# The FFN of a core's first batch, moved into the drain of the first attention

## The chip, the cores and the metric

The kernel is one program for 8 cores of one Trainium2 chip, with no communication between them. Each core gets the same weights and all 32 batches, rotated so that its own 4 batches come first, and writes the outputs of those 4. The metric is the time of one execution on the slowest core, in microseconds.

## The reference

Two layers, each of an attention and an FFN, on x of 32 batches of 128 rows by 1024, all in float32. Cut to what matters here:

```python
# layer 0 attention: linear attention with 8 heads of 64, over each batch's 1024 columns; x1 = x + out / norm * g * sqrt(128)
# layer 0 FFN, on h = layernorm(x1) of a batch:
query = h @ Wq.T                                   # 64 wide
scores = (query @ Wr.T) @ (aux_keys @ Wr.T).T / sqrt(48) + log_rel     # 256 slots
top 8 slots; attn = query . key / sqrt(64) + log_rel; w = softmax(attn)
aux_out = (w @ aux_values) @ Wvd.T @ Wvu.T         # 64, then 1024 wide
norm_var = log1p(var(h)) / (mean(log1p(var(h))) + 1e-6)   # mean over ALL 32 batches
learned = gelu(h @ Wu1.T + bu1) @ Wu2.T + bu2      # 256 wide
u = clip(norm_var * 0.5 + sigmoid(learned) * 2.5, 0, 5)
gate = sigmoid(gate_w1 * clip((u - 0.5) / 1.5, 0, 1) + gate_bias); 0 below 0.05
x2 = x1 + h + gate * aux_out
# layer 1: attention with 32 heads of 32 (8 for keys and values) on layernorm(x2), keys and values from ctx; then a sign-weight FFN
```

The mean over all batches makes every core compute x1 of all 32 batches. Only the gate depends on it; the rest of the FFN needs one batch's rows alone.

## The kernel before

Three programs follow each other on a core, each a block of five engine queues with a barrier at its end: `layer0_attention` (to 1064.6 us), `layer0_ffn_layer1_heads` (to about 1283) and `layer1_out_and_ffn`. Products that need precision are made of three float32r products of a high and a low part (`product`, L89 to L91): a weight or activation is "split" by a rounded copy on ScalarE ("high") and a subtraction on DVE or POOL ("low").

**The attention** has a hand-written order. Each engine's program is a list of steps; a table `AT` gives each step's time in ticks (32 to a batch), and the engine issues them in the order of `u`, steps of all batches merged. At equal ticks the repeated steps come before the single ones. `issue_once(u, LAST, ...)` places the single steps of the last batch's stretch: the products of the core's own keys and values for layer 1 (`make_own_kv` 0 to 3, L518, 24 products each), the tables of slot routes and values (`make_routes`, `make_slot_values`, `make_route`), their copies on ScalarE and the stores on SP (`store_own_kv`, L362). In the drain (no next batch is in flight) TensorE's order is: the last queries turned, own_kv0 and own_kv1 among them, `make_out` 0 and 1 of batch 31, own_kv2, `sum_squares` (L571), own_kv3, `spread_norms` (L578), routes, slot values, route. SP waits there in order: `store_own_kv` b waits for `copy_own_kv` b on ScalarE. PSUM is `k_bank`, `q_wide`, `qT_and_c` and two `o_bank`; own_kv 0 and 1 and the slot tables use `k_bank`.

**The second program** goes in turns: turn n works on batch n's attention, n+1's query and key projections (`qk`), n+2's FFN (`ffn`) and n+3's normalization (`first`), each cut into ten steps `s`. It starts with turn -2, in which only the FFN of batch 0 and the start of batch 1 are done, beside the splits of the 1024 x 1024 query weight. Ahead of that it does in order: SP loads bu1, Wu2 and three single numbers, then x1 of batch 0, 8 tiles of Wq, keys and values of batches 0 and 1 (L1043 to L1059); ScalarE splits `uq_raw`, the joined weights of Wu1 and Wq (L1312); `row_moments` (L835) makes each row's layernorm scale and shift, and 0.5 norm_var from the mean over all batches. The FFN of a batch is, by engine:

- ScalarE `make_h` (L1318), TensorE `turn_h` into the 1024-wide PSUM tile `b_wide`, `high_h`, `low_h`; `up_and_query` (L1148, 24 products of 320 columns)
- `copy_query`, `turn_query`, `copy_queryT`, `score_slots` (L1160), then `pick` on DVE (L1558), `exp_picked`, `turn_picked`, `copy_picked`, `mix_values`, `copy_mix`, `up_values` (L1179)
- beside them `add_bu1`, `gelu`, `tanh_z`, `learn`; and the gate: `tanh_learned`, `uncertainty`, tanh (L1361), `gates`
- `add_ffn` (L1613) makes x2, `row_stats`, POOL's `row_scale` and `make_h2` (L1369) the input of the projections, which `turn_h2` (L1187) turns.

In turn -2 the splits of Wq (`high_wq`, L1314, on ScalarE and `low_wq`, L1507, on DVE) stand at the end of each step `s`, behind that step's FFN work; `make_h2` of batch 0 is at the end of ScalarE's turn. `make_q` of batch 0 comes in turn -1.

## Time and profile before

| what | time |
|---|---|
| runs shown | 1401.78, 1404.36, 1589.52 us (median 1404.36) |
| profiled execution | 1401.48 us, its span 1399.7 us (core 4; cores 1388.8 to 1399.7) |
| TensorE busy | 1284.0 us, 92% of the span |
| DVE, ScalarE, POOL busy | 1153.0, 942.0, 990.5 us |
| mean granted clock of TensorE, core 4 | 0.962 |
| first instruction of the second program | 1064.63 us |
| stores of own keys and values, to landing | median 2.0 us, the last issued at 1062.12 |

The profile is of one execution on its slowest core. Times are in us from the start of the span unless they are marked ns. PE is TensorE's matmul and PEld its weight load (they overlap), DVE VectorE, ACT ScalarE, POOL GpSimd, SP the engine that issues DMAs. PEclk is the granted TensorE clock, 1.00 for 2.4 GHz and 0.50 for 1.2 GHz. L1144 is a line of the kernel. The first program's tiles are named a_, the second's b_, the third's c_.

### The profile page before, as it was taken

How to read it: one execution, taken by the hardware profiler on the slowest of the kernel's cores; microseconds unless marked ns; L12 is line 12 of the kernel's file. 1: busy time of each engine (PE TensorE's matmuls, PEld its weight loads, DVE VectorE, ACT ScalarE, POOL GpSimd, SP SyncE). 2: the span in 40 equal slices, each digit the busy share in tenths (PEclk: the TensorE clock that was granted, in tenths of full speed). 3: DMA queues.
4: the chain of work that ended last, by engine and by line, in shares of the span. 5: the costliest groups of instructions: out<-in, count | busy, mean ns of one | idle time of the engine just before them, and what ended most of it. 6: DMA issues, size and time to landing. Idle time of an engine off the chain costs nothing. (4 is left out here: it accounts for less than half of the span.)

```text
span 1399.7 us, 19396 instructions; the slowest of 8 cores (1388.8 to 1399.7 us)
## 1 busy us (share of the span) xinstructions
PE 1284.0 (92%) x6442; PEld 957.8 (68%) x6442; DVE 1153.0 (82%) x1573; ACT 942.0 (67%) x1561; POOL 990.5 (71%) x771
## 2 busy tenths in 40 slices
PE   4899999999999999999999999999895588983898
PEld 2577777777777777777777777777674466651686
DVE  4899999999999999999999999999732678983612
ACT  4587787878878878787787878877642446654410
POOL 2589999899999999999999899998852213232210
PEclk9999999999999999999999999999996699996999
DMA  4766566655545565555455555547514201054020
GB/s 128 143 142 145 151 144 129 128 113 126 130 106 106 125 129 124 106 137 120 106 111 130 128 115 121 136 91 174 101 53 134 85 30 37 25 179 181 0 75 30
DMA packets 166183, 156.57 MB, mean 112 GB/s; under 512 B 11842, under 2 KB 145796, under 8 KB 164804
## 3 DMA queue, kind: packets, MB, share of 16 engines
q1 hardware_dynamic: 166084, 155.33, 46.6%
q8 instruction: 52, 0.85, 0.3%
q14 instruction: 47, 0.39, 0.1%
HBM read 78.74 MB, written 9.44 MB: 63 GB/s over the span
## 5 line engine op out<-in xcount | busy, mean ns | idle before, releaser
L435 POOL TENSOR_TENSOR a_q_T_lo<-a_q_T_raw,a_q_T_hi 128x512 fp32r<-128x512 f32 x256 | 328.9, 1285 | 60.9 <-ACT a_q_T_raw L675 60.9
L507 PE MATMUL a_qT_and_c<-a_k_expT,a_ctxT 128*128 128x512 f32 x512 | 266.8, 603 | 4.9 <-issue 4.2
L427 POOL TENSOR_TENSOR a_q_sm<-a_q_sm,a_q_inv 128x1024 f32<-128x1024 f32 x128 | 246.3, 1924 | 8.0 <-DVE a_q_inv L790 8.0
L674 ACT CAST a_q_T_hi<-a_qT_and_c 128x512 fp32r<-128x512 f32 x256 | 149.8, 585 | 99.1 <-PE a_qT_and_c L515 96.2
L660 ACT ACTIVATE a_k_exp<-a_k_bank,a_k_neg 128x1024 f32<-128x1024 f32 x126 | 141.2, 1121 | 46.7 <-DVE a_k_neg L766 46.6
L515 PEld LDWEIGHTS a_qT_and_c<-a_ident,a_q_sm 128*128 128x128 f32 x1024 | 125.6, 143 | 67.4 <-issue 59.0
L766 DVE TENSOR_REDUCE a_k_neg<-a_k_bank 128x1 f32<-128x1024 f32 x126 | 150.2, 1192 | 19.9 <-PE a_k_bank L91 19.9
L786 DVE TENSOR_REDUCE a_q_sum<-a_q_sm 128x16 f32<-128x1024 f32 x128 | 153.7, 1201 | 13.4 <-ACT a_q_sm L665 13.4
L780 DVE TENSOR_TENSOR a_q_sm<-a_q_wide,a_q_neg 128x1024 f32<-128x1024 f32 x128 | 156.7, 1224 | 4.4
L777 DVE TENSOR_REDUCE a_q_neg<-a_q_wide 128x16 f32<-128x1024 f32 x128 | 150.6, 1176 | 10.5 <-PE a_q_wide L91 10.5
L515 PE MATMUL a_qT_and_c<-a_ident,a_q_sm 128*128 128x128 f32 x1024 | 155.4, 274 | 2.0 <-ACT a_q_T_raw L675 2.0
L772 DVE STREAM_TRANSPOSE a_k_blocks<-a_k_exp 128x1024 f32<-128x1024 f32 x128 | 154.7, 1227 | 0.2
L89 PE MATMUL a_k_bank<-a_ctx_hi,a_wkT_hi 128*128 128x512 f32 x252 | 131.0, 520 | 24.1 <-ACT a_k_exp L660 13.1
L675 ACT COPY a_q_T_raw<-a_qT_and_c 128x512 f32<-128x512 f32 x256 | 152.5, 596 | 0.0
L665 ACT ACTIVATE a_q_sm<-a_q_sm 128x1024 f32<-128x1024 f32 x128 | 136.3, 1065 | 5.0 <-DVE a_q_sm L780 5.0
L89 PE MATMUL a_q_wide<-a_wqT_hi,a_xn_hl_hi 128*128 128x512 f32 x256 | 112.0, 438 | 0.7 <-DVE a_q_sm L780 0.7
L507 PEld LDWEIGHTS a_qT_and_c<-a_k_expT,a_ctxT 128*128 128x128 f32 x512 | 89.8, 191 | 24.3 <-issue 11.1
L90 PE MATMUL a_q_wide<-a_wqT_lo,a_xn_hl_hi 128*128 128x512 f32 x256 | 101.6, 397 | 0.0
L91 PE MATMUL a_q_wide<-a_wqT_hi,a_xn_hl_lo 128*128 128x512 f32 x256 | 101.3, 396 | 0.0
L91 PE MATMUL a_k_bank<-a_ctx_hi,a_wkT_lo 128*128 128x512 f32 x252 | 101.2, 402 | 0.0
L91 PE MATMUL a_o_bank<-a_q_T_hi,a_mix_hl_lo 128*128 128x512 f32 x256 | 100.7, 393 | 0.0
L90 PE MATMUL a_k_bank<-a_ctx_lo,a_wkT_hi 128*128 128x512 f32 x252 | 100.6, 399 | 0.0
(274 smaller groups left out, 2899.7 us busy)
## 6 DMA issues: line engine op xcount, KB each, us to landing
a_k_expT<-a_k_blocks SPq DMA_DIRECT2D x512, 128.0 KB, 3.2
a_ctx_raw<-in_ctx_dram SPq DMA_DIRECT2D x32, 512.0 KB, 7.7
a_x<-in_x_dram SPq DMA_DIRECT2D x32, 512.0 KB, 6.8
a_ctxT<-in_ctx_T_dram SPq DMA_DIRECT2D x32, 512.0 KB, 5.0
b_wq_raw<-in_L_xattn_Wq_dram SPq DMA_DIRECT2D x8, 512.0 KB, 11.4
wo_raw<-in_L_xattn_Wo_dram SPq DMA_DIRECT2D x4, 1024.0 KB, 11.2
sign_raw<-in_L_ffn_sign_dram SPq DMA_DIRECT2D x4, 1024.0 KB, 20.7
x_scratch<-a_o SPq DMA_DIRECT2D x4, 512.0 KB, 2.6
```

The source lines that it names most:

```text
L89: nc.tensor.matmul(out, lhs[0], rhs[0], start=first, stop=False)
L90: nc.tensor.matmul(out, lhs[0], rhs[1], start=False, stop=False)
L91: return nc.tensor.matmul(out, lhs[1], rhs[0], start=False, stop=last)
L427: nc.gpsimd.tensor_tensor(sm, sm, q_inv[n % 2][:, :].unsqueeze(2).to_broadcast([P, 2 * H0, D0]), ALU.mult).then_inc(q_normed, 1)
L435: nc.gpsimd.tensor_tensor(lo, raw, hi.bitcast(F32), ALU.subtract).then_inc(q_low, 1)
L507: nc.tensor.matmul(c_bank[:, :], ctxT[i % 2][:, m], k_expT[i % 2][:, m], start=(m == 0), stop=(m == KT - 1)).then_inc(c_step, 1)
L515: mm = nc.tensor.transpose(qT_bank[:, t * P:(t + 1) * P], q_sm[s // 2 % NPAIR][:, at:at + P], ident[:, :])
L675: nc.scalar.copy(raw, qT_bank[:, :]).then_inc(q_stored, 1)
L772: nc.vector.transpose(k_blocks[i % 2][:, :, t], k_exp[t % NKE][:, :].rearrange("p (b n) -> p b n", n=QUAD)).then_inc(k_turned, 1)
L777: nc.vector.tensor_reduce(q_neg[n % 2][:, :], qv, AX.X, ALU.max, negate=True).then_inc(q_maxed, 1)
L780: nc.vector.tensor_tensor(q_sm[n % NPAIR][:, :].rearrange("p (h d) -> p h d", d=D0), qv, q_neg[n % 2][:, :].unsqueeze(2).to_broadcast([P, ...
L786: nc.vector.tensor_reduce(q_sum[n % 2][:, :], q_sm[n % NPAIR][:, :].rearrange("p (h d) -> p h d", d=D0), AX.X, ALU.add).then_inc(q_summed, 1)
```

## The change

The FFN steps become functions outside the programs (`ffn_on_pe`, `ffn_on_act`, `ffn_on_dve`, `ffn_on_pool`), made from an object `Ffn` that holds their tiles and semaphores; both programs call them. In the first program the tiles lie beneath attention tiles that are free by then: x1 of batch 0 in `x2`, the third x buffer (batch 30's), h in `o0`, its turned parts in `xn_hl0`, their sum in the raw part of `xn_hl1`, and the 1024-wide PSUM tile is `k_bank`. The second program keeps those addresses free (`kept`) and goes on with the same tiles.

All of batch 0's FFN up to `up_values` and `learn` is done in the first program, in the order of the new `AT`. All four own_kv products use `q_wide`, the routes `qT_bank` and the slot values `c_bank`. uq is split there in two halves; the scales and shifts of the own rows are made there. In the second program's turn -2 only the gate of batch 0, `add_ffn` and `row_stats` are left, with the start of batch 1, which its x1 load now opens; Wq's 8 tiles signal in pairs.

TensorE's order behind `make_out` of batch 31 becomes: routes, slot values, route, `sum_squares`, own_kv2, turn_first, spread_norms 0 and 1, up_first, own_kv3, turn_first_query, score_first, turn_first_picked, mix_first, up_first_values. SP's: store_own_kv0, load_first_small, store_own_kv1, load_first_x, store_own_kv2, store_own_kv3. ScalarE's: take_out0, high_uq1, copy_own_kv0, take_out1, scale_keys, copy_routes, copy_slot_values, scale_route, copy_own_kv1, make_first_h, high_first, copy_first_query, copy_own_kv2, tanh_first, copy_first_queryT, copy_own_kv3, exp_first, copy_first_picked, copy_first_mix. DVE's: see_x1 of batch 30, low_uq0, floor_norm, low_uq1, prepare_small, scale_out0, low_first, scale_out1, add_first_bu1, see_x1 of batch 31, gelu_first, pick_first, learn_first. POOL's: inverse_norm, add_first, add_x of batch 31.

```diff
-    "load_ffn": 100, "load_own_ctxT": -27, "load_wkv": -20, "load_slots": -6, "store_own_kv0": 33,
-    "store_own_kv1": 39, "store_own_kv2": 57, "store_own_kv3": 82,
+    "load_ffn": 100, "load_first_x": 53, "load_first_small": 33, "load_own_ctxT": -23, "load_wkv": -18,
+    "load_slots": -15, "store_own_kv0": 28, "store_own_kv1": 38, "store_own_kv2": 58, "store_own_kv3": 90,
...
+    "make_vo": -40, "turn_first": 62, "up_first": 74, "turn_first_query": 77, "score_first": 86,
+    "turn_first_picked": 93, "mix_first": 97, "up_first_values": 97, "make_own_kv0": 32, "make_own_kv1": 38,
+    "make_own_kv2": 56, "make_own_kv3": 76, "make_routes": 51, "make_slot_values": 52, "make_route": 53,
...
+            def load_first_x():
+
+                done(sp, x1_made, LAST - 1)
+                landed(sp, x1_stored, 0)
+                sp.dma_start(f.x1[0][:, :], x1_dram[0]).then_inc(f.x1_in.sems[0], 16)
...
             def make_own_kv(b):
-                bank = (k_bank if b < 2 else q_wide)[:, (b % 2) * HALF:(b % 2 + 1) * HALF]
+                bank = q_wide[:, (b % 2) * HALF:(b % 2 + 1) * HALF]
                 if b < 2:
-                    done(pe, k_exped, T0 * LAST + T0 - 1)
+                    done(pe, q_less, B * KT // 2 - 1)
                 else:
-                    done(pe, q_less, B * KT // 2 - 1)
+                    pe.wait_ge(own_kv_copied, b - 1)
...
+            def turn_first():
+                done(pe, k_exped, T0 * LAST + T0 - 1)
+                turn_h(first)
+
+            def up_first():
+                up_and_query(first)
...
+            def make_first_h():
+                done(act, x1_seen, 2 * (LAST - 1) + 1)
+                make_h(first)
...
-            sp.dma_start(bu1[:, :], w["L0_ffn_bu1"].partition_broadcast(P)).then_inc(s_load, 16)
-            sp.dma_start(wu2[:, :], w["L0_ffn_Wu2"][0].partition_broadcast(P)).then_inc(s_load, 16)
...
             def start(eng, i):
-                load_x1(i)
+                load_x1(i.after())
                 load_wq()
...
+                    if ffn is not None and ffn.index == 0:
+                        if s == 0:
+                            tanh_learned(ffn)
+                            make_h(first)
+                        elif s == 1:
+                            tanh_gate(ffn)
+                        elif s == 2:
+                            high_h(first)
...
-            nc.scalar.copy(wuq[0][:, :, :], uq_raw[:, :, :]).then_inc(s_uq_high, 1)
             moments_act(act)
...
+                    if ffn is not None and ffn.index == 0:
+                        if s == 0:
+                            uncertainty(ffn)
+                        elif s == 1:
+                            gates(ffn)
+                            add_ffn(ffn)
+                        elif s == 2:
+                            row_stats(ffn)
+                            low_h(first)
```

## Rows read from the trace of the kernel before

**Rows 1.** Busy time by stretch: window, length, busy us by engine, PEclk, DMA, GB/s.

```profile
1064.00:1088.00 24.00, 9.53 (x36) 8.42 (x37) 6.69 (x16) 7.36 (x10) 4.17 (x9) 0.55 0.72 227
1088.00:1109.00 21.00, 8.15 (x20) 3.73 (x18) 17.33 (x38) 12.78 (x19) 2.35 (x1) 0.53 0.19 66
1109.00:1147.00 38.00, 33.33 (x165) 26.48 (x165) 25.22 (x59) 18.30 (x35) 11.55 (x11) 0.95 0.10 34
```

**Rows 2.** Timeline (start, duration, engine, line): the two programs' border.

```profile
1060.56 0.64 PE L546 MATMUL a_k_bank<-a_slot_tables,a_wr_and_wrT 48*64 48x256 f32 x2
1064.63 0.34 SPq L1043 DMA_DIRECT2D b_bu<-in_L_ffn_bu_dram  x1
```

**Rows 3.** Timeline of the second program: the FFN of batch 0.

```profile
1086.82 0.33 PE L1158 MATMUL b_wide<-b_ident,b_query 128*128 128x128 f32 x1 [0.30 <-ACT b_query L1338]
1087.50 1.13 PE L1163 MATMUL b_wide<-ffn_route,b_queryT 65*128 65x512 f32 x2 [0.35 <-ACT b_queryT L1342]
1093.78 0.43 DVE L1561 MAX8 b_top<-b_wide 128x8 f32<-128x256 f32 x1
1098.33 0.39 ACT L1363 ACTIVATE b_gate<-b_gate,b_tiny 128x1 f32<-128x1 f32 x1 [0.20 <-DVE b_gate L1593]
1099.86 3.78 PE L1184 MATMUL b_wide<-ffn_wvuT,b_mixT 64*128 64x512 f32 x4 [0.57 <-ACT b_mixT L1367]
1104.37 1.28 DVE L1620 SCALAR_TENSOR_TENSOR b_x<-b_wide,b_gate,b_xh 128x1024 f32<-128x1024 f32 x1
1107.77 0.58 ACT L1333 CAST b_hT_hi<-b_wide 128x512 fp32r<-128x512 f32 x1 [0.27 <-PE b_wide L1144]
1112.00 1.24 ACT L1376 ACTIVATE b_h<-b_x,b_ln 128x1024 f32<-128x1024 f32 x1 [3.64 <-POOL b_ln L1109]
1114.48 1.04 PE L1191 MATMUL b_q<-b_ident,b_h 128*128 128x128 f32 x8
```

**Rows 4.** Timeline of the drain: sum_squares, own_kv3's first product, x1 of batch 31.

```profile
1047.99 1.84 PE L575 MATMUL a_o_bank<-a_ones,a_sq 128*128 128x1 f32 x16
1049.69 0.48 PE L89 MATMUL a_q_wide<-a_wkv_hi,a_own_ctxT_hi 128*128 128x512 f32 x1
1057.44 2.34 POOL L450 TENSOR_TENSOR a_o<-a_x,a_o 128x1024 f32<-128x1024 f32 x1 [5.68 <-DVE a_o L810]
```

**Rows 5.** Timeline: up_and_query, first and last of 24, batch 2, then batch 0.

```profile
1138.29 0.41 PE L89 MATMUL b_wide<-b_uq_high,b_hT_hi 128*128 128x320 f32 x1 [1.41 <-DVE b_hT_lo L1518]
1141.77 0.31 PE L91 MATMUL b_wide<-b_uq_high,b_hT_lo 128*128 128x320 f32 x1
1080.34 0.63 PE L89 MATMUL b_wide<-b_uq_high,b_hT_hi 128*128 128x320 f32 x1 [1.40 <-DVE b_hT_lo L1518]
1086.21 0.31 PE L91 MATMUL b_wide<-b_uq_high,b_hT_lo 128*128 128x320 f32 x1
```

**Rows 6.** Landing times by tile: the three numbers, then b_x, then Wq's raw tiles.

```profile
DMA to landing us min/median/max: 5.8/7.0/7.3
DMA to landing us min/median/max: 2.6/3.5/10.7
DMA to landing us min/median/max: 9.4/11.4/14.0
```

**Rows 7.** Landing of x1 issued at 1066.91; Wq's eight issues behind it.

```profile
DMA to landing us min/median/max: 8.6/8.6/8.6
L1041 SPq DMA_DIRECT2D b_wq_raw<-in_L_xattn_Wq_dram x8: 433/629/2527, 1067.4 to 1074.2; - x8
```

**Rows 8.** Groups by line (count, busy us, mean ns), 1080 to 1130: ScalarE's splits.

```profile
L1316 ACT CAST wide_weights<-b_wq_raw 128x1024 fp32r<-128x1024 f32 x8 | 8.2, 1034 | 0.0
```

**Rows 9.** TensorE's first instruction after a gap; the clock there and at 1300.

```profile
997.86 2.04 PE L507 MATMUL a_qT_and_c<-a_k_expT,a_ctxT 128*128 128x512 f32 x2 [4.15 <-issue]
997.00:998.00 1.00, 0.14 (x1) 0.17 (x2) 0.00 (x0) 0.00 (x0) 1.00 (x1) 0.50 0.02 6
1300.00:1302.00 2.00, 0.02 (x1) 0.02 (x1) 2.00 (x2) 2.00 (x3) 0.84 (x1) 1.00 0.00 0
```

More of the change, by code:

```diff
@@ new lines, in ffn_on_pe, with turn_h, up_and_query, turn_query @@
+def ffn_on_pe(nc, pe, f):
+    def turn_h(i):
+        need(pe, f.h_made, i, 1)
+        need(pe, f.x2_made, i.before(1), 1)
+        for t in range(KT):
+            mm = nc.tensor.transpose(f.wide[:, t * P:(t + 1) * P], f.h[:, t * P:(t + 1) * P], f.ident[:, :])
+            if t % 4 == 3:
+                mm.then_inc(f.h_turned.sem, 1)
+    def up_and_query(i):
+        need(pe, f.hT_low, i, 2)
+        pe.wait_ge(f.uq_low_made, 2)
+        for t in range(KT):
+            mm = product(nc, f.wide[:, 0:UQ], [m[:, t] for m in f.hT], [m[:, t] for m in f.wuq], t == 0, t == KT - 1)
+        mm.then_inc(f.uq_ready.sem, 1)
+    def turn_query(i):
+        need(pe, f.query_copied, i, 1)
+        nc.tensor.transpose(f.wide[:, HALF:HALF + P], f.query[:, :], f.ident[:, :]).then_inc(f.query_turned.sem, 1)
+    def score_slots(i):
+        need(pe, f.queryT_copied, i, 1)
+        nc.tensor.matmul(f.wide[:, HALF:DM], f.queryT[:, :], f.route[:, :], start=True, stop=True).then_inc(f.scored.sem, 1)
+    def turn_picked(i):
+        need(pe, f.picked_exp, i, 1)
+        need(pe, f.z_step, i, 1)
+        for s in range(2):
+            mm = nc.tensor.transpose(f.wide[:, s * P:(s + 1) * P], f.picked[:, s * P:(s + 1) * P], f.ident[:, :])
+        mm.then_inc(f.picked_turned.sem, 1)
+    def mix_values(i):
+        need(pe, f.pickedT_copied, i, 1)
+        for s in range(2):
+            mm = nc.tensor.matmul(f.wide[0:BOT, HALF:HALF + P], f.values[:, s], f.pickedT[:, s], start=(s == 0), stop=(s == 1))
+        mm.then_inc(f.mixed.sem, 1)
+    def up_values(i):
+        need(pe, f.mixT_copied, i, 1)
+        for half in range(2):
+            cols = slice(half * HALF, (half + 1) * HALF)
+            mm = nc.tensor.matmul(f.wide[:, cols], f.mixT[:, :], f.wvuT[:, cols], start=True, stop=True)
+        mm.then_inc(f.aux_ready.sem, 1)
+    return turn_h, up_and_query, turn_query, score_slots, turn_picked, mix_values, up_values
@@ L153, in layer0_attention, with ffn_on_pool, add_h @@
+def ffn_on_pool(nc, pool, f):
+    def add_h(i):
+        need(pool, f.h_made, i, 1)
+        need(pool, f.x1_in, i, 1)
+        need(pool, f.x2_made, i.before(1), 1)
+        nc.gpsimd.tensor_tensor(f.xh[:, :], f.x1[i.odd][:, :], f.h[:, :], ALU.add).then_inc(f.xh_added.sem, 1)
+    return add_h
+def layer0_attention(nc, sems, w, ffn, f, keep, rows, x1_dram, kv_dram):
     with ExitStack() as ctx:
@@ L212, in layer0_attention @@
         ctxT = [sb(f"ctxT{r}", [P, KT, P]) for r in range(2)]
+        ln_stats, ln_mv, ln = sb("ln_stats", [P, 2, 6]), sb("ln_mv", [P, 2]), sb("ln", [P, 4])
+        k_neg, k_inv = sb("k_neg", [P, T0]), sb("k_inv", [P, T0])
+        k_sum = [sb(f"k_sum{r}", [P, T0]) for r in range(NKS)]
+        q_neg, q_sum, q_inv = ([sb(f"{name}{r}", [P, 2 * H0]) for r in range(2)] for name in ("q_neg", "q_sum", "q_inv"))
+        q_T = [landing(f"q_T{half}", [P, KT // 2, T0, P]) for half in range(2)]
+        c_sb = sb("c_sb", [P, HD0])
@@ new lines, in layer0_attention @@
+        wr, wrT = wr_and_wrT[0:RDIM, 0:BOT], wr_and_wrT[0:BOT, BOT:BOT + RDIM]
+        wkT = landing("wkT", [P, HD0])
+        f.uq_high, f.query, f.queryT, f.bu1, f.wu2 = f.beneath(("uq_high", [P, KT, UQ], F32R), ("query", [P, P], F32), ("queryT", [BOT + 1, P], F32),
+                        ("bu1", [P, UH], F32), ("wu2", [P, UH], F32))
+        k_expT1 = sb("k_expT1", [P, KT, HD0])
+        x_sb += [sb("x2", [P, DM])]
+        o_sb = [sb("o0", [P, DM])]
+        xn_hl = [landing(f"xn_hl{r}", [P, DM]) for r in range(2)]
@@ L1069, in turn @@
                             sp.dma_start(tile[:, n:n + 2], w[name][:, n:n + 2]).then_inc(loaded, 16)
-                if first is not None:
+                if first is not None and first.index > 1:
                     load_x1(first)
@@ L1280, in turn @@
                         weigh_values(i, qk, 0)
-                    if ffn is not None:
+                    if ffn is not None and ffn.index > 0:
                         if s == 0:
@@ L1453, in turn @@
                         exp_scores(i, s)
-                    if ffn is not None:
+                    if ffn is not None and ffn.index > 0:
                         if s == 0:
@@ L1482, in turn @@
                         high_qT(qk)
-                    if first is not None:
+                    if first is not None and first.index > 1:
                         if s == 6:
@@ L1688, in turn @@
                         low_qT(qk)
-                    if first is not None:
+                    if first is not None and first.index > 1:
                         if s == 5:
@@ L1693, in turn @@
                             low_h(first)
-                if ffn is not None:
+                if ffn is not None and ffn.index > 0:
                     row_stats(ffn)
```

555 lines of the change are left out of this document (296 added, 259 removed), and 4 rows, old and new, of the table AT.

## The prediction

> **What bounds the kernel now.** I read the page first, then the stretch table around the end of the attention, then the order of time there. TensorE is 92% busy, at the full clock nearly throughout; the exception is a hole after the attention. TensorE is saturated until 1061.2, when the last product of the slot tables ends, and the second program starts its first instruction at 1064.63 [rows 1, 2]. The reader is to see in rows 1 that for the 45 us from 1064 to 1109 TensorE is busy 17.7 us, at a granted clock of 0.55 and 0.53, and that from 1109 it is back at 33.3 of 38 us. So this hole is a chain of latencies: one batch's FFN, alone. It starts with the load of x1 [rows 7], has its query turned at 1086.82, picking at 1093.78, last product from 1099.86, x2 from 1104.37, and ends when h2 of batch 0 is turned at 1114.48 [rows 3]. From there the turns run back to back, and everything behind them moves with that instruction. The measure of this change is that instant, call it T: now it lies 49.85 us behind the second program's start.
>
> **What happens inside the attention (added).** The drain's TensorE queue is full, so moved TensorE work adds in full unless it falls into a gap; nothing before sum_squares of batch 31 moves by more than 1 us (POOL's own_scale, ScalarE's first uq half and two small DVE operations stand ahead of steps whose results TensorE, with own_kv0 and own_kv1 in front of it, fetches later). Making the slot tables first and own_kv2 after sum_squares only changes their order. Going through it in order:
> 1. own_kv2 takes own_kv3's old time, 5.6 us; it begins after sum_squares of 1.84 us and ends at about 1054.7, for now the two run from 1047.99 to 1055.3 [rows 4].
> 2. x1 of batch 0 loads behind store_own_kv1 on SP, which waits for copy_own_kv1, behind scale_route on ScalarE: issued at about 1049.3. Rows: 2.6 to 10.7 us to landing, 3.5 the median [rows 6]; I take 4, as the DMA queues are empty but for five small loads. With h of 1.24 us that is 1054.6, in time for TensorE. What waits otherwise is turn_first, and behind it, in order, spread_norms and all the rest.
> 3. turn_first 1.1, spread_norms 1.0: 1057. low_first sits on DVE between scale_out0 and scale_out1 and ends at 1058.9: a gap of 1.8 us on TensorE. The last x1 is added about 2 us late (POOL now starts at 1057.44 [rows 4]); only the moments wait for it, and they are needed after this block anyway.
> 4. up_first: 24 products, 3.6 us at the full clock (1138.29 to 1141.9), 6.2 where it began at half [rows 5]. I take 3.6: 1062.6.
> 5. own_kv3 stands ahead of turn_first_query: 5.6 more, 1068.2.
> 6. The rest is a bare chain with nothing beside it: turned query to scores 1.8 us (1086.82 to 1088.63), then pick, exponent, turn, mix and up_first_values 9.9 (1093.78 to 1103.64, which is 3.78 behind 1099.86) [rows 3]. With hand-offs 11.8: TensorE ends at 1080.0, and own_kv3's copy and store lie beside it. gelu, tanh and learn, about 3 us, lie beside as well; a table load of 1.3 us, if there is one, too.
> So the attention ends 18.8 us later on TensorE. Now the store of own_kv3 adds 3.4 us between TensorE's end and the new program (1061.2 to 1064.63) [rows 2]; a barrier without it I estimate at 0.4, since that store was issued at 1062.12 and stores of own_kv take 2.0 to landing (profile's list of issues). The second program starts at 1080.4 instead of 1064.6: **+15.8**. Ends: 13 (the clock full to the end of the chain saves 2.6) and 20 (x1 late by 1.7, up_first at half 2.6).
>
> **What is left of the hole (removed).** Counted from the second program's start:
> - Its queue now opens with x1 of batch 1 and Wq, no longer with five small loads. Those take 5.8 to 7.3 us each [rows 6], and x1 right behind them 8.6 [rows 7]. Without them I take 4.1 for x1 (rows of b_x alone: 3.5). The Wq tiles land in order, the first 9.4 behind its issue at 1067.4 and the last 14.0 behind 1074.2 [rows 6, 7], so 7 tiles in 11.4 us, 1.63 each: the first pair at +7.2. If the lag is not the small loads' doing, at +12.
> - The gate's first half (moments, tanh_learned, uncertainty) needs about 4.5 us and is hidden by that. But on ScalarE tanh_gate stands behind high_wq(0), and so behind the first pair: 1.0 for the split, 0.4 for the tanh, 0.8 for the gates beside and after low_wq(0) of 1.2, making +10.3; x2 1.3, +11.6 [rows 3, 8].
> - h of batch 1 waits for x2 to leave the wide bank; turned and copied twice it is 2.7 us (1105.65 to 1108.35 [rows 3]), +14.3. Only then come the six other Wq splits on ScalarE, at 0.96 apart (8.2 busy for eight [rows 8], overlapping by 0.07 each): +20.1. make_h2 is behind them: 1.24 [rows 3], +21.4. up_and_query of batch 1 ran beside that, from +15.7 to +21.2 (5.5, begun at half the clock), and T is +21.5. The last Wq tile lands at +17 and does not hold it; DVE's splits end at +22.5, ahead of the first projection.
> So T moves from 49.85 to 21.5: **-28.3**. With late tiles 26.3, **-23.5**.
>
> **Sum.** 15.8 - 28.3 = **-12.5 us**. The profiled execution took 1401.48 us (span 1399.7 and 1.8 around it): 1389.0. The median shown, 1404.36, is of three runs of which one is far off and the fastest is 1401.78; I forecast **1390**. Nothing in the last program gets shorter or longer: its weights are issued behind the last projection and move with it.
>
> **A rule against this change.** TensorE stood idle for 4.15 us before 997.86, and the grant there is 0.50, while from 1300 to 1302, with 0.02 us of work in 2.00, it stayed 1.00 [rows 9]. The gap in step 3 is of the second kind. The Trainium skill (TensorE: Matmul & The Clock Gate, "The HAM clock gate") says the array's default is throttled and activity releases it, so thinly spread work, such as this chain, runs at half the clock. Rows 1 agree: 0.53 in the old hole. By that rule at its harshest step 4 and step 5 run at half as well; the price stands as rival B.
>
> **The rivals.**
> A. My forecast, **1390**, chance 0.60; 1383 to 1397 from the ends above.
> B. The gap in step 3 costs the clock. up_first 2.6 more; own_kv3's 24 products at half take as much again until the clock is back, at most 3. Then 1395. Against it: a gap as long was harmless in rows 9. Chance 0.15.
> C. The drain hides more than I think: the query chain, 11.8, beside own_kv3 or the store, as before in the overlapped turns. Then 1378. Against it: the queue has turn_first_query behind own_kv3 and nothing else is left to run. Chance 0.07.
> D. Slower: the moved loads. Each waits at the slow end of the rows: x1 of batch 0 10.7 instead of 4 (TensorE stalls in turn_first, +6.7), and the first Wq pair at 14.0 behind its issue, +15 instead of +7.2 (+7.8, as tanh_gate, x2 and six splits are behind it). That is +14.5 against -12.5: **1403**. It decides once the two lateness together pass 12.5. For it: 8.6, 10.7 and 14.0 all occur; against it: each of these shared the queue with 4 MB or with small loads [rows 6, 7]. Chance 0.10.
> E. Something not seen, of either sign: 0.08.
>
> **Numbers.** The likeliest is 1390. The range 1380 to 1401 takes in A, B and most between A and D, leaving out C and D's end. What a measurement of this kernel can tell from no change is about 2%, 28 us. Faster by that would need 1376: half of C, 0.05. Slower by it: 0.02, from E alone, as D ends within 2%. The rest, 0.93, is within 2%.
>
> **What would show it.** Right: first instruction of the second program near 1080; own_kv3 directly ahead of the turned query; no small loads after it; T 21 to 22 us behind it; tanh_gate behind the first high_wq; the grant 1.00 through own_kv3. Wrong: turn_first waiting on DMA beyond 1057 (D), a grant of 0.5 from 1058 (B), the second program starting before 1070 (C), or a turn behind T of another length than now, which no step here allows.

## The result, and the profile after

The changed kernel takes 1387.22 us in the median of its runs (fastest 1386.22), the kernel before 1403.29 on the same chip: ratio 0.9886, 95% interval 0.9870 to 0.9902. The forecast was 1390. The gain of 1.1% is clear of its interval, and below the 2% that the forecast named as what a measurement tells. Run again beside the last experiments, the ratio was 0.9891 (0.9873 to 0.9909). A kernel's time is that of its slowest core, and the cores differ by 10 us and more, so the parts are read from all eight cores and given as medians. In the traces of e5 and e8 cores 0 to 3, in that of e6 cores 0 and 1 and in that of e12 cores 2 and 3 showed a lower granted clock than the others, and spans and ends there are read from the other cores.

Each row of this table is a median over the timelines of the eight cores, in us:

| stretch | before | after | change | forecast |
|---|---|---|---|---|
| span's start to the last take_out of batch 31 | 1041.4 | 1036.6 | -4.9 | 0 |
| from there to TensorE's last instruction in the attention | 18.0 | 37.2 | +19.2 | +18.8 |
| from there to the second program's first instruction | 3.43 | 0.29 | -3.1 | -3.0 |
| second program's start to T (h2 of batch 0 turned) | 47.7 | 21.8 | -25.8 | -28.3 |
| T to the third program | 166.75 | 166.55 | -0.2 | 0 |
| third program to the end | 116.55 | 116.9 | +0.3 | 0 |
| span | 1394.5 | 1379.75 | -14.75 | -12.5 |

The page's head after, for the slowest core, which is now core 5 (before it was core 4):

```profile
span 1386.1 us, 19408 instructions; the slowest of 8 cores (1373.9 to 1386.1 us)
PE 1281.6 (92%) x6442; PEld 956.2 (69%) x6442; DVE 1158.7 (84%) x1575; ACT 942.5 (68%) x1562; POOL 995.1 (72%) x770
```

TensorE's instructions are as many as before (6442 records), only elsewhere. The drain is best read on core 4, the core of the rows ahead of the prediction. Timeline of TensorE there (start, us, engine, line, operation, out<-in, idle before and its releaser):

```profile
1034.88 3.79 PE L788 MATMUL a_qT_and_c<-a_slot_tables,a_slot_valuesT 128*128 128x64 f32 x32
1039.17 1.95 PE L850 MATMUL a_o_bank<-a_ones,a_sq 128*128 128x1 f32 x16
1040.97 0.48 PE L90 MATMUL a_q_wide<-a_wkv_hi,a_own_ctxT_hi 128*128 128x512 f32 x1
1043.04 0.63 PE L91 MATMUL a_q_wide<-a_wkv_lo,a_own_ctxT_hi 128*128 128x512 f32 x1
1048.16 1.03 PE L186 MATMUL a_k_bank<-a_ident,a_o 128*128 128x128 f32 x8
1051.67 0.42 PE L90 MATMUL a_k_bank<-b_uq_high,a_xn_hl_hi 128*128 128x320 f32 x1 [1.60 <-DVE a_xn_hl_lo L293]
1055.29 0.39 PE L90 MATMUL a_q_wide<-a_wkv_hi,a_own_ctxT_hi 128*128 128x512 f32 x1
1060.76 0.27 PE L200 MATMUL a_k_bank<-a_ident,b_query 128*128 128x128 f32 x1
1065.81 0.46 PE L211 MATMUL a_k_bank<-a_ident,b_picked 128*128 128x128 f32 x2 [3.24 <-ACT b_picked L268]
1068.19 3.77 PE L226 MATMUL a_k_bank<-ffn_wvuT,b_mixT 64*128 64x512 f32 x4 [0.35 <-ACT b_mixT L273]
```

The reader is to see the forecast's steps in their order: slot tables, sum_squares, own_kv2, turn_first (1048.16), a gap of 1.60 behind low_first, up_first (3.6 us), own_kv3 (5.5 us), then the bare query chain of 11.2 us to 1071.96. Their places in time are 7 to 8 us earlier than forecast on this core, because the drain itself began earlier (its last take_out at 1035.0 instead of 1043.2). The one thing that was not forecast is inside own_kv2: its products of 128x512 last 0.63 at 1043.04, where they last 0.39 at full clock. The stretch table shows the grant (length, busy time of PE, PEld, DVE, ACT and POOL, PEclk, DMA share, GB/s), first two stretches in own_kv2, then one in own_kv3:

```profile
1040.00:1044.00 4.00, 4.00 (x20) 3.41 (x21) 1.97 (x6) 0.16 (x2) 2.60 (x1) 0.78 0.56 197
1044.00:1048.00 4.00, 4.00 (x16) 3.18 (x15) 0.00 (x0) 1.20 (x1) 2.61 (x2) 0.80 0.00 0
1056.00:1060.00 4.00, 4.00 (x19) 3.33 (x18) 2.71 (x8) 0.66 (x2) 0.00 (x0) 1.00 0.18 68
```

What is left of the hole, on core 4, from the second program's start at 1072.26. ScalarE, and T on TensorE:

```profile
1079.51 1.04 ACT L1578 CAST wide_weights<-b_wq_raw 128x1024 fp32r<-128x1024 f32 x1 [2.35 <-DMA b_wq_raw<-in_L_xattn_Wq_dram]
1080.46 0.38 ACT L1586 ACTIVATE b_gate<-b_gate,b_tiny 128x1 f32<-128x1 f32 x1
1086.55 5.78 ACT L1578 CAST wide_weights<-b_wq_raw 128x1024 fp32r<-128x1024 f32 x6
1092.23 1.24 ACT L1595 ACTIVATE a_o<-b_x,b_ln 128x1024 f32<-128x1024 f32 x1
1093.90 1.03 PE L1452 MATMUL b_q<-b_ident,a_o 128*128 128x128 f32 x8
```

These answer to [rows 3]: the first split waits for its pair until +7.25, tanh_gate stands right behind it, six splits run from +14.3, h2 is begun at +20.0 and turned at +21.6.

Two things in the table had no step in the forecast: the 4.9 us gained before the drain, and, hidden in the fifth row, the first scores of batch 0, which come 20.5 us behind T on four cores and 22.1 on the four others (20.8 on all eight before). The first experiments are about these.

### The profile page after: what moved, and what is told of

Its sections match the earlier page's. It is cut to its first block and busy times, and to the rows that moved or that the text cites. A ratio compares the mean times of both kernels' runs of the same rounds, so it can differ in the third digit from the quotient of the medians.

```text
span 1386.1 us, 19408 instructions; the slowest of 8 cores (1373.9 to 1386.1 us)
## 1 busy us (share of the span) xinstructions
PE 1281.6 (92%) x6442; PEld 956.2 (69%) x6442; DVE 1158.7 (84%) x1575; ACT 942.5 (68%) x1562; POOL 995.1 (72%) x770
## 5 line engine op out<-in xcount | busy, mean ns | idle before, releaser
L971 ACT ACTIVATE a_k_exp<-a_k_bank,a_k_neg 128x1024 f32<-128x1024 f32 x126 | 141.5, 1123 | 42.3 <-DVE a_k_neg L1126 42.2
L90 PE MATMUL a_k_bank<-a_ctx_hi,a_wkT_hi 128*128 128x512 f32 x252 | 130.4, 518 | 21.7 <-ACT a_k_exp L971 11.5
L756 PEld LDWEIGHTS a_qT_and_c<-a_k_expT,a_ctxT 128*128 128x128 f32 x512 | 89.1, 189 | 21.8 <-issue 8.7
L90 PE MATMUL a_o_bank<-a_q_T_hi,a_mix_hl_hi 128*128 128x512 f32 x256 | 100.2, 391 | 0.0
```

Source lines behind the costliest of these rows:

```text
L90: nc.tensor.matmul(out, lhs[0], rhs[0], start=first, stop=False)
L756: nc.tensor.matmul(c_bank[:, :], ctxT[i % 2][:, m], k_expT[i % 2][:, m], start=(m == 0), stop=(m == KT - 1)).then_inc(c_step, 1)
```

## The experiments

Times of experiments are ratios to the kernel before in runs on the same chip; 0.9886 to 0.9891 is the changed kernel's.

### e1: only the tiles' places

```
 kernel before, attention's tiles:
-ident ones bo g wqT wkT vo ... x0..x3 ctxT ctx xn_hl ln k_* k_exp ... k_expT0 k_expT1 q_neg.. q_sm q_T c_sb mix_hl sq o0 o1
+ident ones bo g vo ... x0 x1 ctxT ln k_* q_neg.. q_T c_sb mix_hl sq wqT wkT k_expT1 x2 o0 xn_hl x3 ctx k_exp ... k_expT0 q_sm o1
```

> The kernel before with one thing changed: the attention's tiles stand in SBUF in the order of the changed kernel (small statistics tiles and the q_T tiles ahead of the weights, the second key tile ahead of the third x tile). No instruction and no order differs from before. Question: in the changed kernel one batch of the attention takes 30.78 us instead of 30.90, and the last take_out is 4.9 us earlier (median of the cores), which my forecast did not have. Theory P: the placement does it. Then a batch takes 30.78 here too, the last take_out comes 3.4 to 4.9 us earlier than before, and the time is 1399 to 1400 (ratio 0.997). Rival Q: it is not the placement (something in the program's code or in this one execution). Then a batch takes 30.90 and the time is 1403 (ratio 1.000).

Measured: 0.9972 (0.9962 to 0.9982), 1398.28 us. The loads of x are issued once a batch; the first and the twentieth of them between 150 and 760 us, on core 1, in the kernel before:

```profile
160.78 0.43 SPq L313 DMA_DIRECT2D a_x<-in_x_dram  x1
747.86 0.43 SPq L313 DMA_DIRECT2D a_x<-in_x_dram  x1
```

and in e1:

```profile
158.77 0.42 SPq L317 DMA_DIRECT2D a_x<-in_x_dram  x1
743.69 0.43 SPq L317 DMA_DIRECT2D a_x<-in_x_dram  x1
```

Nineteen batches in 587.08 us are 30.90 each, in 584.92 us 30.785 each. The changed kernel has 584.92 too, in both its traces. So the placement alone does it, 0.115 us a batch, 3.3 us over the 29 batches of the steady part, with the same instructions in the same order and TensorE without a gap in either. The last take_out came at 1036.3 in e1 (median), so e1 has the whole of the first row of the table. The traces show where the time lies. Counted from each product's start to the next one's, over these nineteen batches on core 1, the 0.115 us are no single wait but a few ns in many of the 128x512 products: 0.034 us a batch in the eight of `a_wqT_lo` with `a_xn_hl_hi` (each 0.228 to 0.240 us before, 0.224 to 0.233 in e1), 0.024 in the eight of `a_ctx_lo` with `a_wkT_hi`, 0.024 in the eight of `a_q_T_hi` with `a_mix_hl_lo`, and less in others. Core 4 has the same sums. Which tile's place counts was not tried; Theory P holds, the mechanism beneath it is open.

### e2: own_kv3 over the query chain

```
-"make_own_kv3": 76, "copy_own_kv3": 90, "tanh_first": 75
+"make_own_kv3": 88, "copy_own_kv3": 92, "tanh_first": 90
```

> The changed kernel with own_kv3 behind the turned query and the scores of batch 0 instead of ahead of them, and on ScalarE tanh behind the copy of the turned query, own_kv3's copy behind the exponent. Now 11.2 us follow own_kv3's last product on core 4 (1060.76 to 1071.96), 4.5 of them waits of TensorE, and up_first_values takes 3.77 at half the clock. Theory H (what I called the drain hiding the chain, rival C): own_kv3's 5.5 us lie over picking (3.24 of waiting), and the clock is full behind it (up_first_values 1.9): attention ends 4 to 5.5 us earlier, 1382 to 1383 (ratio to before 0.985). Rival K: own_kv3's copy and store come last again, with the border of 3.4 us that the kernel before had; then the gain shrinks to 1 to 2, 1385.5.

Measured: 0.9868 (0.9854 to 0.9883), 1382.58 us. TensorE on core 5, from the turned query:

```profile
1058.20 1.10 PE L205 MATMUL a_k_bank<-ffn_route,b_queryT 65*128 65x512 f32 x2 [0.44 <-ACT b_queryT L258]
1064.59 0.38 PE L211 MATMUL a_k_bank<-a_ident,b_picked 128*128 128x128 f32 x2
1065.70 0.65 PE L218 MATMUL a_k_bank<-b_pickedT,ffn_values 128*64 128x128 f32 x4 [0.73 <-ACT b_pickedT L277]
1066.70 1.98 PE L226 MATMUL a_k_bank<-ffn_wvuT,b_mixT 64*128 64x512 f32 x4 [0.35 <-ACT b_mixT L273]
```

The turned pick waits for nothing now, as own_kv3 fills the 3.24 us, and up_first_values lasts 1.98 instead of 3.77, as the clock is still full. From own_kv0's start to TensorE's end it takes 52.2 us in the median instead of 57.5: 5.3 less, as theory H had it, and the border stayed 0.29 on all cores, against K. Cores on which own_kv2 took the same time give the edit's own worth: 50.8 after 55.8 where it took 5.7, 52.4 after 57.5 where it took 7.3, so 5.1. (Cores 0 and 2 of e2 have 52.0 with the shorter own_kv2, as turn_first waited 1 us for x1.) The mean span of the trace is 6 us less (1373.6 after 1379.7), the time 3 to 5 us (ratio 0.9868 after 0.9886 and 0.9891; e4, on the same chip, took 1386.44). In this trace the slowest core, core 2, was one whose last take_out came at 1039.65, whose T lay at +23.2 and whose third program took 120.2 instead of 116.5. It is one execution, though: over the four runs of e2 and the four of e4 the mean of the cores is 4.5 us less and the slowest core 4.4 less.

### e3: the memsets of k_diag

```
-pool.wait_ge(s_wq_low, KT)
 for part in range(2):
+    pool.wait_ge(s_wq_low, KT // 2 * (part + 1))
     nc.gpsimd.memset(k_diag[part]...)
```

> The changed kernel with the two memsets of k_diag on GpSimd waiting for 4 and 8 of the low splits of Wq instead of both for 8. In the changed kernel a tensor_scalar of gelu (batch 1) on VectorE, 0.29 us elsewhere, lasts 5.16 us on cores 2, 5, 6 and 7, ending with the second memset, and 1.3 to 1.7 on the others, ending with the first; on these four the first scores of batch 0 come 22.1 us behind T instead of 20.5. Theory M: the operation stands until GpSimd's memsets are over. Then with the first memset begun 4 us earlier it ends with the second on all cores, 1 to 2 us long, scores 20.5 behind T everywhere, and the slowest core is 1.6 us faster: 1385.6. Rival N: the 5.16 has another cause (the operation waits for something of batch 1): it stays on the four cores, and the time is 1387.2.

Before it, the changed kernel on core 5, first the two memsets on GpSimd, then gelu's tensor_scalar on VectorE:

```profile
1099.38 3.52 POOL L1437 MEMSET b_k_diag_hi<- 128x4096 f32 x1 [4.55 <-DVE wide_weights L1727]
1102.84 3.52 POOL L1437 MEMSET b_k_diag_lo<- 128x4096 f32 x1
1101.35 5.16 DVE L306 TENSOR_SCALAR b_zt<-b_zt 128x256 f32<-128x256 f32 x1
```

It ends at 1106.51, 0.15 behind the second memset. And e3 on core 2:

```profile
1092.55 3.53 POOL L1437 MEMSET b_k_diag_hi<- 128x4096 f32 x1
1097.09 3.52 POOL L1437 MEMSET b_k_diag_lo<- 128x4096 f32 x1 [1.01 <-DVE wide_weights L1727]
1099.06 1.70 DVE L306 TENSOR_SCALAR b_zt<-b_zt 128x256 f32<-128x256 f32 x1
```

It lasts 1.27 to 1.71 on all eight cores and the first scores come 20.48 to 20.58 us behind T. So theory M's mechanism is shown. The kernel before had the same collision, but there the operation met the second memset (0.60 to 2.00 long on the eight cores), so there was never a second one to wait for. The Trainium skill (SBUF — State Buffer, "Who interferes with whom") says that a tensor_scalar can take a port that VectorE shares with GpSimd, and that whoever comes first holds it for a whole instruction; a tensor_tensor with a GpSimd that only writes is free of it. The trace agrees: the tensor_tensor in front of this operation took its usual 0.41. Why the operation got in between the memsets on four cores and not on the four others is not shown. Of the time, nothing is seen: 0.9898 (0.9882 to 0.9915), 1387.48 us, mean span 1379.8 as before. The 1.6 us were on four cores, and in this run another core was last.

### e4: the gate ahead of the first split

```
 ScalarE, first turn:   tanh_learned
+                       tanh_gate
                        make_h(batch 1); high_wq(0)
-                       tanh_gate
 VectorE: gates and add_ffn likewise ahead of low_wq(0)
```

> The changed kernel with the gate of batch 0 (tanh_gate on ScalarE, gates and add_ffn on VectorE) ahead of the first split of Wq. My forecast had x2 of batch 0 held by the first pair of Wq tiles, because tanh_gate stands behind the first split (measured: split at +8.8, add_ffn at +11.9 behind the second program's start on core 5). Theory G: without that, add_ffn ends near +7, the turns of batch 1 and up_and_query 5 to 6 us earlier, and T is set by ScalarE's eight splits alone, the last at +18 to +19: T moves from +22.8 to about +19.7, 3 us faster, 1384 (ratio 0.9865). Rival L: the Wq tiles hold the splits (the last landed at +16 to +17 and they are spaced by the landing), or the turned weights are needed anyway: T moves by under 1 us or the first projection waits instead; 1386.5 to 1387.

Measured: 0.9900 (0.9885 to 0.9914), 1386.44 us. ScalarE's splits on core 5, where the second program started at 1074.11:

```profile
1082.99 1.99 ACT L1578 CAST wide_weights<-b_wq_raw 128x1024 fp32r<-128x1024 f32 x2 [2.72 <-DMA b_wq_raw<-in_L_xattn_Wq_dram]
1086.22 1.99 ACT L1578 CAST wide_weights<-b_wq_raw 128x1024 fp32r<-128x1024 f32 x2 [0.26 <-DMA b_wq_raw<-in_L_xattn_Wq_dram]
1090.99 1.99 ACT L1578 CAST wide_weights<-b_wq_raw 128x1024 fp32r<-128x1024 f32 x2 [2.78 <-DMA b_wq_raw<-in_L_xattn_Wq_dram]
1093.48 1.99 ACT L1578 CAST wide_weights<-b_wq_raw 128x1024 fp32r<-128x1024 f32 x2 [0.50 <-DMA b_wq_raw<-in_L_xattn_Wq_dram]
```

x2 is early now (+6.9 on all cores, +10.9 to +13.2 before the edit), and instead every pair of splits waits for its transfer, on this core the last until +19.4. T moved by 1.1 us in the median (20.75), not by 3: near rival L's value. Two bounds stand behind the order that I had put at the centre. On cores 0, 1, 5 and 6 it is still h2, behind ScalarE's splits and so behind the landing of Wq. On cores 2, 3, 4 and 7 h2 was ready 0.4 to 1.8 us before T, which waited for up_and_query of batch 1. That one began at +14.3 at the earliest, 7.4 us behind x2, because low_h stands on VectorE behind two low splits and `row_stats`. Nor is all of the 1.1 us a gain: the first scores come 22.0 us behind T in the median instead of 21.3, so they are 42.2 us behind the program's start instead of 43.0.

### e5: the slot products between the out products

```
-"make_routes": 51, "make_slot_values": 52, "make_route": 53, "make_own_kv2": 56, "copy_routes": 54
+"make_routes": 46, "make_slot_values": 47, "make_route": 48, "make_own_kv2": 55, "copy_routes": 45
```

> The changed kernel with the three slot products between the two last out products instead of behind them, and own_kv2 ahead of sum_squares. In the changed kernel TensorE's granted clock is 0.50 to 0.9 for some us in own_kv2 on seven of eight cores, though TensorE is never idle there: in front of it stand 32 products of 64 columns, then 16 of one column. From the last take_out to TensorE's end it takes 35.5 us on core 0, where the grant stayed 1.00, and 37.0 to 38.6 on the others. Theory C: two stretches of narrow products back to back cost the clock. Apart from each other they don't: own_kv2 takes 5.6 us on every core, the grant is 1.00 to own_kv3's end, and the stretch from the second last out product to TensorE's end is 1.5 to 3 us shorter on all cores but one: time 1384 to 1386. Rival D: the grant falls all the same, or sum_squares' chain, no longer covered by own_kv2, delays spread_norms, low_first and up_first by as much: 1387.

own_kv2 took 5.65 us on all eight cores: it keeps its clock once the slot products no longer stand directly ahead of sum_squares. The edit also moves own_kv2 ahead of sum_squares; that sum_squares alone doesn't cost the clock is seen in the kernel before, where own_kv3 follows it and took 5.79 us on all eight cores. But from own_kv0's start to TensorE's end it was 58.7 to 60.3 on cores 4 to 7, against a median of 57.5 in the changed kernel: 1 to 3 longer. On core 7, stretches behind own_kv2:

```profile
1052.00:1056.00 4.00, 2.56 (x14) 1.93 (x12) 1.70 (x5) 1.07 (x2) 3.48 (x2) 0.63 0.02 4
1056.00:1060.00 4.00, 3.63 (x14) 3.63 (x15) 0.97 (x2) 0.00 (x0) 2.36 (x1) 0.52 0.00 0
```

TensorE idles 1.44 of 4 us, because nothing covers sum_squares' chain and the wait for h of batch 0 any more, and then up_first runs at a grant of 0.52 (5.1 to 5.4 us on cores 0, 6 and 7, 3.8 on the others). The waits alone cost about 3 us: on cores 4 and 5, where up_first took 3.8, the stretch is 58.7 and 58.8, and 55.8 on core 0 of the changed kernel, whose clock was full too. Both halves of the expectation came true: C for own_kv2, D for the sum. There is no ratio of times for this kernel.

### e6: the context loads behind the last shuffle

```
-"load_own_ctxT": -23, "load_slots": -15      (own_ctxT and wkv on one semaphore)
+"load_own_ctxT": -13, "load_slots": -12      (own_ctxT on a semaphore of its own)
```

> The changed kernel with the four loads of the own batches' context (2 MB) issued behind the shuffle of the last batch's keys instead of ahead of it, on a semaphore of their own, and the slot loads behind them. In every kernel so far TensorE waits once in the last batch, at add_to_c, which needs that shuffle: 1.0 to 4.7 us in the kernel before (median 3.8), 1.1 to 3.4 in the changed kernel (median 2.6), and the cores that wait longest end last. Theory S: these loads delay the shuffle (its 16 issues take 11.8 us instead of 10.3, landing 6.1 instead of 3.2). Then the wait falls to 1 us or less everywhere, and the time by 2 to 3: 1384.5. Rival W: it is the 2 MB of Wk and Wv in rows of 1 KB, landing after 13.7 and 18.3 us, that are ahead still: the wait stays, 1387.

This is about the gap of [rows 9]. The wait of add_to_c for the last shuffle, on core 5 of the changed kernel, where the shuffle's sixteen issues took 11.76 us:

```profile
992.59 1.10 PE L756 MATMUL a_qT_and_c<-a_k_expT,a_ctxT 128*128 128x512 f32 x2 [2.84 <-issue]
```

and in e6 the issues on core 5, and the wait on core 4:

```profile
975.04 10.44 SPq L548 DMA_DIRECT2D a_k_expT<-a_k_blocks  x16
985.53 2.01 SPq L574 DMA_DIRECT2D a_own_ctxT_raw<-in_ctx_T_dram  x4
990.55 1.10 PE L756 MATMUL a_qT_and_c<-a_k_expT,a_ctxT 128*128 128x512 f32 x2 [0.61 <-issue]
```

The wait's median is 0.4 us, its longest 1.5; in the changed kernel 2.6 and 3.4, and in its second trace 2.3 and 4.0. Theory S holds for the wait, but not by the length of the issues, which was 10.4 to 12.1 us for the sixteen on all cores (11.0 to 13.4 in the changed kernel). What fell is the landing of the last: 3.2 to 3.9 us behind its issue on seven cores and 5.7 on core 5, the one that waited longest, after 4.6 to 5.9. The ratio (0.9976, 0.9942 to 1.0011) is too wide to tell 2 us; on cores 4 to 7 the spans were 1374.1 to 1380.7, in the changed kernel 1375.9 to 1386.1.

### e7: x1 ahead of the small loads, in the kernel before

```
 second program on SP:
-load_small(); load_x1(0); load_wq()
+load_x1(0); load_small(); load_wq()
```

> The kernel before with one part of the change alone: the five small loads of the second program issued behind x1 of batch 0 instead of ahead of it. My forecast took the 8.6 us to landing of x1 there as the small loads' doing, against 3.5 for a lone load of x1, and counted on 4 in the changed kernel. Theory Q: the queue in front is the cause. Then x1 lands 4 to 4.5 us behind its issue, h of batch 0 and all behind it start about 4 us earlier as long as the moments (4.5 us) allow, T falls from 47.7 (median) to about 44, and the time to 1399.5 (ratio 0.997). Rival P: it is the border itself or Wq behind it that slows the load: 8 us again, or the gain is lost since bu1 now lands later: ratio 1.000.

Measured: 1.001 (0.9979 to 1.0042). ScalarE's h of batch 0 on core 5, where the program started at 1061.10, and the issues there (KB each, median us to landing):

```profile
1073.34 1.24 ACT L1328 ACTIVATE b_h<-b_x,b_row 128x1024 f32<-128x1024 f32 x1 [8.27 <-DVE b_row L1514]
```

```profile
b_x<-x_scratch SPq DMA_DIRECT2D x1, 512.0 KB, 4.7
b_tiny<-in_L_ffn_gate_bias_dram SPq DMA_DIRECT2D x1, 0.5 KB, 9.3
```

x1 lands 3.2 to 5.1 us behind its issue on the eight cores, where it took 5.0 to 8.7 in the kernel before (8.6 on the core of [rows 7]). But h didn't start earlier: on this core it waits for its row, and VectorE makes that only behind the preparation of the small tiles, which now land after 9.3. On the cores where they land early, h starts at +8.72, as at the earliest in the kernel before (+8.71). The lag belongs to the small loads, as I had put it; moving x1 past them gains nothing, since both are needed. That taking them out of the program gains was not tried alone; in the changed kernel h of batch 1 starts at +3.3 to +5.4. Rival P in its second half.

### e8 and e11: the edits together

e8 is the changed kernel with the edits of e2 to e6 all at once.

> The changed kernel with five edits together: own_kv3 behind the scores of batch 0 (alone: attention's last stretch 5.3 us shorter in the median, ratio 0.9868), the first memset of k_diag after four splits (alone: scores 20.57 behind T on all cores, 1.6 less on four), the gate of batch 0 ahead of the first split (alone: T 1.1 earlier in the median), the slot products between the out products, and the context loads behind the shuffle. If they add: 5.3 + 1.0 + 1.0 + 1.5 + 2 = 10.8 less than the changed kernel in the mean of the cores: 1376 to 1378, ratio 0.981. If the slowest core goes on being chosen by other things (the landing of the Wq tiles, the tail of the third program, which differs by 4 us between cores), half of it: 1381, ratio 0.985.

Measured: 0.9899 (0.9830 to 0.9968). On cores 4 to 7 the spans were 1371.7 to 1379.0 (changed kernel: 1375.9 to 1386.1), but own_kv0 to TensorE's end took 55.1 us where e2 has 52.2: the edit of e5 costs about 3 us here. So e11 leaves it out, and has 52.4.

> The changed kernel with four of the edits tried so far (without that of the slot products, which made the stretch from own_kv0 to TensorE's end 1.5 us longer): own_kv3 behind the scores, the first memset after four splits, the gate ahead of the first split, the context loads behind the shuffle. Sum of what each showed in its trace, median of the cores: 5.3 + 0.8 + 1.1 + 1.9 = 9 us: mean span 9 us under the changed kernel's, ratio 0.982. If the edits get in each other's way as in the run of five: 5 us, 0.985.

Measured: 0.9840 (0.9823 to 0.9857), 1381.93 us. This beats both kernels. In its trace the wait of add_to_c is 0.46 at most, the attention's last stretch 32.1 (37.2 in the changed kernel), the border 0.29, T at 21.65 as in the changed kernel (21.8 and 21.7), and the mean span 1373.3, 6.4 less (6.8 less than in the changed kernel's second trace); the page's head:

```profile
span 1376.5 us, 19409 instructions; the slowest of 8 cores (1369.5 to 1376.5 us)
```

The edits don't add to the 9 us of the expectation: that of e4 gave nothing here. x2 is early (+6.9), but on every core T follows h2, and h2 the splits, whose last tile lands at +17.3 to +19.3.

### e9: the changed kernel again

> The changed kernel itself once more, on the chip of the next three, as their measure: ratio to before 0.9886 again if that ratio does not hang on the chip (0.987 to 0.990). In its trace TensorE's wait in the last batch, the length of own_kv2 and the first scores behind T will be other on each core than in the first trace, if they are a matter of when transfers and memsets happen to meet; a batch of the attention takes 30.785 us again if it is a matter of where the tiles stand.

Measured: 0.9891 (0.9873 to 0.9909). A batch takes 30.785 again. The rest is indeed other on each core: own_kv2 is slow on cores 1, 3, 4 and 6 instead of all but 0; the first scores come 20.6 us behind T on cores 1, 4 and 6, 22.1 on 0, 2 and 7 and between on 3 and 5, where it was 22.1 on 2, 5, 6 and 7.

### e10 and e12: the first two Wq tiles in the drain

```
+def load_first_wq():                       # on SP, behind load_first_x
+    done(sp, q_stored, KT * LAST + KT - 1)
+    for n in range(2):
+        sp.dma_start(f.raw[n], w["L1_xattn_Wq"][n * P:(n + 1) * P, :]).then_inc(f.first_raw_loaded, 16)
+f.raw = [q_sm[2][:, :], q_sm[0][:, :]]
```

> The changed kernel with the first two of Wq's eight tiles loaded in the attention's drain, behind x1 of batch 0, into two tiles that held queries; the other six at the second program's start. Theory L (what the run with the gate ahead of the splits left): the hole's end hangs on Wq's landing, first pair at +8.8 and then 1.6 a tile, with tanh_gate behind the first split. With the pair already there, the first split starts at about +5.6 (behind h of batch 1 or tanh_learned), x2 ends 2.5 to 3 us earlier and the last pair lands 3 us earlier: T at +19 instead of +21.9 in the median, 1384 (ratio 0.9865). Rival M: the moments, h of batch 1 (+6.6) and ScalarE's order are as late as the pair was: T by 1 us at most, ratio 0.988.

Measured: 0.9883 (0.9854 to 0.9912). ScalarE on core 4, program start at 1075.48:

```profile
1080.30 1.03 ACT L1587 CAST wide_weights<-a_q_sm 128x1024 fp32r<-128x1024 f32 x1
1081.24 0.38 ACT L1595 ACTIVATE b_gate<-b_gate,b_tiny 128x1 f32<-128x1 f32 x1
1087.33 5.78 ACT L1587 CAST wide_weights<-b_wq_raw 128x1024 fp32r<-128x1024 f32 x6
```

The first split starts at +4.8 without waiting, and T lies at 19.4 in the median instead of 21.8 and 21.7: 2.3 less, theory L. In the time it isn't seen, and the interval is too wide to tell 2 us: in this trace core 5 was last, with a T at +20.2 but 170.2 us from T to the third program (166.8 in the median).

> The four edits and the first two Wq tiles in the drain. With the gate ahead of the splits and the first pair there, only three pairs have to land: T at +16 to +17.5 instead of +21.9. With the 8 us of the other edits: 12 to 13 us under the changed kernel's, ratio 0.979 to 0.980. Rival: at +16 ScalarE's eight splits (7.7 us) and up_and_query at half the clock are the bound, T +18 to +19, ratio 0.981.

Measured: 0.9865 (0.9840 to 0.9889), no better than e11 by what this can tell. T lay at 19.4 to 20.6 on all cores, above even the rival's value of 18 to 19. On core 0, VectorE's two low splits, GpSimd's addition for batch 1, TensorE's up_and_query, h2 and its turn:

```profile
1073.50 4.51 DVE L1735 TENSOR_TENSOR wide_weights<-a_q_sm,wide_weights 128x1024 fp32r<-128x1024 f32 x2
1073.76 3.16 POOL L344 TENSOR_TENSOR a_xn_hl_raw<-b_x_o,a_o 128x1024 f32<-128x1024 f32 x1 [6.17 <-DVE b_x L1801]
1080.66 0.64 PE L90 MATMUL a_k_bank<-b_uq_high,a_xn_hl_hi 128*128 128x320 f32 x1 [4.99 <-DVE a_xn_hl_lo L294]
1081.87 1.24 ACT L1604 ACTIVATE a_o<-b_x,b_ln 128x1024 f32<-128x1024 f32 x1
1086.18 1.03 PE L1461 MATMUL b_q<-b_ident,a_o 128*128 128x128 f32 x8
```

h2 is ready at 1083.1 and turned 3.1 us later, as up_and_query of batch 1 stands in front in TensorE's queue. It waited 4.99 us for low_h on VectorE, which stands behind the two low splits; the second of them lasted 3.38 us instead of 1.22, beside GpSimd's addition, and ended 1.1 us behind it. Then up_and_query took 5.7 us, as it started at half the clock, instead of the 3.6 of [rows 5]. So neither Wq nor ScalarE bounds the hole any longer there, but VectorE's order and TensorE's clock. Moving low_h ahead of the low splits was not tried.

## Why the prediction was right, and where it was not

The time was right to 3 us, and one of the terms that make it up is missing. The drain, the border and the hole, which the forecast summed to -12.5, came to -9.7 in the medians of the table; the missing term is -4.9. That the two errors have opposite signs is luck. The sign "second program near 1080" missed in part for the same reason: it started at 1071.7 to 1076.7. (The forecast also counted from core 4, on which the attention ended last before.)

**Missing: the steady part.** "Nothing before sum_squares of batch 31 moves by more than 1 us" is wrong: the last take_out moved by 4.9. I counted instructions, and these do not change; the diff also moves nearly every tile of the attention, and I put that at nothing without naming it. e1 shows it is worth 3.3 us in the steady batches. The other 1.3 to 1.6 lie in the wait for the last shuffle, whose median fell from 3.8 to 2.6: it varies from 1.0 to 4.7 between cores of one trace, and its median was 2.1 in e7 with the old placement, so its change is within what it does by itself. e6 shows that the context loads ahead of the shuffle make most of it.

**Steps 1 to 6, the drain: +18.8 forecast, +19.2 measured, the border as forecast.** But step 1 missed: own_kv2 is 5.6 us only where the clock is full. It took 7.3 to 8.4 on 7 of 8 cores here, and 7.2 to 8.6 on 47 of the 72 cores in the nine traces that have this order; never on the 24 cores of the kernel before and its two variants, where the slot products come last, and never on the 16 with the slot products moved (e5, e8). The step that failed is that of a clock taken as full through own_kv2. I had looked for the clock's loss in gaps (rival B) and it came where TensorE shows 4.00 busy of 4.00, behind 32 products of 64 columns and 16 of one. Core 0, at full clock, has +17.6, so the other steps were together 1.2 too large: x1 was issued at 1042.26 on core 5, 5.5 us behind the last take_out, where step 2 has 6.1, and landed in 3.6 (I took 4; 3.3 to 4.3 on the eight cores), the gap was 1.60 (1.8), up_first 3.6 (3.6), own_kv3 5.5 (5.6), the chain 11.2 (11.8). **Rival B** priced a loss after the gap: the grant there was 1.00 on the core shown, and the rule of the Trainium skill at its harshest (TensorE: Matmul & The Clock Gate, "The HAM clock gate") did not apply to steps 4 and 5. It fits the last part of the chain, where up_first_values took 3.77 and, with own_kv3 close ahead, 1.98 in e2. By the record's busy time alone the drop in own_kv2 could not have been told.

**What is left of the hole.** On core 4, the core I read, every step is within 0.5 us: first pair +7.25 (+7.2), x2 done +11.7 (+11.6), T +21.6 (+21.5). The term of -28.3 was still mis-sized, by 2.5 in the median: 49.85 was the longest hole of eight (46.5 to 49.85), and the median is 47.7. A lag of small loads on that core had made it long ([rows 7]; 5.4 us for x1 on core 5 instead of 8.6). The 5.8 to 7.3 us that I gave to all five small loads are those of the three single numbers alone ([rows 6]). The slowest core of a run is the wrong one to size a gain that every core gets. In the other traces of the old second program the hole is 46.4 to 52.3, so the number wanders by itself. What I named as its cause, tanh_gate behind the first split, was half of it: e4 shows the transfers right behind it, e10 that with the first pair there T falls by 2.3. And e4 and e12 show a third bound that I had not seen, low_h behind the low splits on VectorE.

**Behind T** I wrote that no turn changes. The first scores of batch 0 came 1.3 later on four cores and 0.3 earlier on four. The change moved the memsets of k_diag against batch 1's gelu by about 3 us: the operation arrives 2.0 to 2.4 us behind the start of the first memset, where it arrived 5.1 to 6.5 us behind it, during the second (e3). It is a step that I should have costed as moved past a queue: GpSimd's last work in the opening turn.

**The rivals.** C (the drain hides the chain, 1378) did not happen, and e2 shows why: the order forbids it, and another order gives 5.1 to 5.3 us. D (late loads, 1403) did not either: x1 of batch 0 landed 3.3 to 4.3 us after its issue, and the first pair at +6.4 to +8.7, on the eight cores. In the second trace, on core 7, x1 took 6.2 us, and TensorE stood 1.58 us in turn_first, the wait that D priced.

## What to carry to other kernels

Before counting instructions, look whether a change moves tiles in SBUF; if it does, the steady part is open by a few tenths of a per cent, and the same kernel with the tiles moved alone tells it. Where a chain of latencies ends a program, put the last independent block of wide products inside the chain, not ahead of it: it hides the waits and keeps the clock full for what follows. Size a gain by the median of all cores and of several executions: the slowest core of one trace is the one where chance has added most, before the change and after it. When an order is loosened, look at all the engines that the next product waits for; behind ScalarE's splits stood the transfers, and beside them VectorE's order.

## What the runs showed of the hardware that was not expected

- The same instructions in the same order took 30.90 us a batch with one placement of tiles in SBUF and 30.785 with another, on every core read, in four traces.
- A grant of 0.50 to 0.80 while TensorE's records have no gap (above), on some cores of one execution and not on others.
- A tensor_scalar of 0.29 us on VectorE stood for 5.16 us on four cores: it let two memsets of GpSimd of 3.52 us pass, though it was waiting when the first ended. On the other four, arriving 1.96 to 2.35 us behind the first memset's start like the rest, it got in between the two.
- A subtraction of 1.22 us on VectorE with both inputs in SBUF lasted 2.6 to 3.4 us on all eight cores of e12 while an addition ran on GpSimd, and ended about 1 us behind it.
